# Convolution of k and v on half blocks, with their grids loaded twice and 12 transfers a head

**Profiler page.** How to read it: one execution, slowest core, us unless ns; L and a number is a source line. 1 busy time by engine, 2 the same in 40 slices (tenths; PEclk the granted TensorE clock), 3 DMA queues, 4 the chain that set the end, 5 groups by cost and what they waited for, 6 DMA issues and landing times. The chain is left out here.

```text
span 3243.1 us, 72706 instructions
## 1 busy us (share of the span) xinstructions
PE 3033.4 (94%) x28192; PEld 2067.9 (64%) x28192; DVE 1947.0 (60%) x3459; ACT 1396.7 (43%) x2097; POOL 1241.3 (38%) x848
## 2 busy tenths in 40 slices
PE   3999999999999996999999999999967999999999
PEld 1566565655666665888888888888853555555454
DVE  7665665656666553454455445445457788777773
ACT  2636455454636344554555554555412222222220
POOL 4133131404123124544544554554454443544430
PEclk9999999999999998999999999999968999999999
DMA  6585756666584558666676676676333333433331
GB/s 200 173 253 142 212 173 189 186 176 196 143 255 123 178 165 193 165 160 146 160 166 145 153 169 147 162 166 145 91 119 111 128 120 112 145 130 130 114 115 72
DMA packets 310029, 504.95 MB, mean 156 GB/s; under 512 B 20528, under 2 KB 203952, under 8 KB 297392
## 3 DMA queue, kind: packets, MB, share of 16 engines
q1 hardware_dynamic: 309680, 500.09, 55.3%
HBM read 277.06 MB, written 222.95 MB: 154 GB/s over the span
## 5 line engine op out<-in xcount | busy, mean ns | idle before, releaser
L1696 PE MATMUL bank<-o_XQ,o_w 128*128 128x512 f16 x2304 | 517.6, 383 | 4.3 <-POOL o_XQ L1346 4.0
L994 POOL TENSOR_TENSOR c_Xv<-c_Pv,c_Xv 128x1088 f16<-128x1088 f32 x128 | 275.5, 2186 | 542.2 <-ACT c_Xv L1012 542.2
L1696 PEld LDWEIGHTS bank<-o_XQ,o_w 128*128 128x128 f16 x2304 | 225.1, 98 | 274.1 <-issue 10.0
L116 PE MATMUL bank<-c_W5k,c_Xk 128*128 128x128 f16 x2048 | 354.0, 220 | 23.0 <-DVE c_Xk L1049 18.0
L116 PE MATMUL bank<-c_W5v,c_Xv 128*128 128x128 f16 x2048 | 352.1, 220 | 4.0 <-issue 4.0
L117 PE MATMUL bank<-c_W5k,c_Xk 128*128 128x128 f16 x2048 | 354.0, 220 | 0.0
L118 PE MATMUL bank<-c_W5k,c_Xk 128*128 128x128 f16 x2048 | 354.0, 220 | 0.0
L117 PE MATMUL bank<-c_W5v,c_Xv 128*128 128x128 f16 x2048 | 352.1, 220 | 0.0
L118 PE MATMUL bank<-c_W5v,c_Xv 128*128 128x128 f16 x2048 | 352.1, 220 | 0.0
L116 PE MATMUL bank<-d_XH,d_wqh 128*128 128x512 f16 x768 | 294.5, 384 | 29.8 <-DVE d_XL L523 12.5
L117 PE MATMUL bank<-d_XH,d_wql 128*128 128x512 f16 x768 | 294.1, 383 | 0.0
(11 more groups left out here) (179 smaller groups left out, 8136.4 us busy)
## 6 DMA issues: line engine op xcount, KB each, us to landing
grids<-d_G SPq DMA_DIRECT2D x48, 2312.0 KB, 12.0
c_Pk<-grids SPq DMA_DIRECT2D x32, 1156.0 KB, 8.5
c_Pv<-grids SPq DMA_DIRECT2D x32, 1156.0 KB, 13.6
c_Pq<-grids SPq DMA_DIRECT2D x32, 1156.0 KB, 17.6
d_X<-xp SPq DMA_DIRECT2D x32, 1024.0 KB, 13.5
d_XR<-xp SPq DMA_DIRECT2D x64, 512.0 KB, 4.3
x1a<-d_XR SPq DMA_DIRECT2D x64, 512.0 KB, 5.8
qconv<-c_Q SPq DMA_DIRECT2D x256, 128.0 KB, 6.5
```

The lines of the kernel that those rows point to most:

```text
L116: nc.tensor.matmul(out, wh, mh, start=start, stop=False)
L994: pool.tensor_tensor(rows_of_blocks(kind, odd, i, 1), grid_rows(kind, odd, i), rows_of_blocks(kind, odd, i, 0), ALU.subtract).then_inc(spl ...
L1696: ins = nc.tensor.matmul(ps(("c", i))[:], w1[:, tap * 2 + kt, mt * 128:(mt + 1) * 128], view(XQ[par], kt * PADW * PADW + (8 * n + tap // 3 ...
```

**Timings so far.**

| what | value |
|---|---|
| time, median of three | 3249.6 us |
| profiled execution | 3244.9 us, span 3243.1 us |
| TensorE busy (PE) | 3033.4 us, 94% |
| VectorE, ScalarE, GpSimd busy | 60%, 43%, 38% |
| convolution stage, first to last of its k, v, q matmuls | 1237.1 to 2362.9 us |
| 1500 to 1700 us: PE busy, granted clock, transfer engines' share, GB/s | 197.51 of 200 us, 0.99, 0.68, 158 |
| same stretch: VectorE, ScalarE, GpSimd busy | 96.25, 110.52, 103.10 us |
| bytes over all | 504.95 MB, 156 GB/s |

**Computes.**

```python
# layer 0, on the group-normalised x of 8 images, 256 channels, 64 x 64
qkv = _conv2d(x, w_qkv)                                  # 1x1, 256 -> 768 channels
agg = _conv2d(qkv, w_dw, groups=3 * td, pad=SCALE // 2)  # 5x5, each channel by itself
agg = _conv2d(agg, w_pw, groups=3 * HEADS)               # 1x1, 8 -> 8 within each of 3 x 32 groups
ms = jnp.concatenate([qkv, agg], axis=1)                 # 64 heads of 24: q, k, v of 8 each
q = jax.nn.relu(q)
k = jax.nn.relu(k)                                       # v gets a column of ones
kv = jnp.einsum('bgnd,bgne->bgde', k, v)
out = jnp.einsum('bgnd,bgde->bgne', q, kv)
out = out[..., :-1] / (out[..., -1:] + EPS)
x = x + _conv2d(out, w_proj)
# layer 1
x = x + _L1_conv_ref(_gn(x), weight, bias)               # 3x3, 256 -> 256, quantised to f16
```

**Change tried.** For k and v, two of the four block shifts become matmuls over 128 output columns and two become matmuls over 64 columns that write one half of the outputs. For this the grid tiles of k and v are loaded in two halves of 64 partitions, one of them one block column further, each with two pages (8 positions x 8 channels a page), so that every grid value is loaded twice. These tiles are held once and not twice (q keeps two buffers), so a load waits for the split of the head just before. The grid's four rows of positions are stored in reverse order, by four transfers. Kernels of k and v come in two transfers of 64 partitions each with half the columns, those of q in one; q is stored in two transfers per head in a layout with longer runs. That makes 12 transfers a head where there were 23. The third stage reads q with two transfers of 1 KB runs in place of one of 2 KB runs. ScalarE splits v, k, q of the next head after image pairs 0, 1, 2 (before: v, q, k), and VectorE's part for k comes after pairs 1 and 2.

```diff
                     place = (T % 2) * 2 + T // 2 if T < 4 else T
-                    sp.dma_start(dview(K.grids, place * (128 * POS * NB * GRID) + b * GRID,
-                                       (POS * NB * GRID, 128), (NB * GRID, POS), (1, GRID)),
-                                 view(G[T % 3], 0, (GRID, POS), (1, GRID))).then_inc(g_stored[T % 3].sem, 16)
+                    for ay in range(BLK):
+
+                        sp.dma_start(dview(K.grids, place * (128 * POS * NB * GRID) + b * GRID
+                                           + (BLK - 1 - ay) * BLK * NB * GRID,
+                                           (POS * NB * GRID, 128), (NB * GRID, BLK), (1, GRID)),
+                                     view(G[T % 3], ay * BLK * GRID, (GRID, BLK), (1, GRID)))\
+                            .then_inc(g_stored[T % 3].sem, 16)
...
     SHIFTS = ((0, 0), (0, 1), (1, 0), (1, 1))
+
+
+    HALVES = ((0, 0, 2, 0, 128), (1, 1, 0, 0, 128), (1, 0, 4, 0, 64), (0, 1, 0, 64, 64))
     with ExitStack() as st:
...
-        P = [{k: sb(f"P{k}{i}", [128, NB, GRID], f32) for k in KIND} for i in range(2)]
-        W5 = [{k: sb(f"W5{k}{i}", [128, 2 * TW], f16) for k in KIND} for i in range(2)]
+        P = {k: sb(f"P{k}", [128, 2, NB * GRID], f32) for k in KIND}
+        W5 = [{k: sb(f"W5{k}{i}", [128, 2 * TW if k == "q" else TW], f16) for k in KIND} for i in range(2)]
...
-        p_in = [{k: signal(f"p_in_{k}{i}", 1, 16) for k in KIND} for i in range(2)]
-        w_in = [{k: signal(f"w_in_{k}{i}", BLK, 16) for k in KIND} for i in range(2)]
-        q_stored = [signal(f"q_stored{i}", NB, 16) for i in range(2)]
+        p_in = {k: signal(f"p_in_{k}", 2, 16) for k in "kv"}
+        q_in = [signal(f"q_in{i}", 1, 16) for i in range(2)]
+        PARTS = {"k": 2, "v": 2, "q": 1}
+        w_in = [{k: signal(f"w_in_{k}{i}", PARTS[k], 16) for k in KIND} for i in range(2)]
...
         def rows_of_blocks(kind, odd, i, part):
 
-            half, dx = i // 2, i % 2
-            return view(X[odd][kind], ((half * 4 * 2 + part) * 2 + dx) * SHIFTED,
+            half, which = i // 2, i % 2
+            return view(X[odd][kind], ((half * 4 * 2 + part) * 2 + which) * SHIFTED,
                         (4 * SHIFTED, 4), (BLOCKS, GW), (1, BLOCKS))
 
         def grid_rows(kind, odd, i):
-            half, dx = i // 2, i % 2
-            return view(P[odd][kind], half * 4 * GRID + dx, (GRID, 4), (GW, GW), (1, BLOCKS))
+
+            half, which = i // 2, i % 2
+            at = odd * NB * GRID + which if kind == "q" else which * NB * GRID
+            return view(P[kind], at + half * 4 * GRID, (GRID, 4), (GW, GW), (1, BLOCKS))
+
+        def wait_grids(e, kind, odd, use, h):
+            if kind == "q":
+                e.wait_ge(q_in[odd].sem, q_in[odd].at(use, 0))
+            else:
+                e.wait_ge(p_in[kind].sem, p_in[kind].at(h, 1))
...
                 def load_kernels(odd, h, kind, again=True):
                     if again:
                         sp.wait_ge(full[kind].sem, full[kind].at(h - 2, PAIRS - 1))
-                    for a in range(BLK):
-                        sp.dma_start(W5[odd][kind][a * 32:(a + 1) * 32, :],
-                                     dview(K.kern5, (KIND[kind] * HEADS + h) * (32 * 2 * EROW) + (BLK - 1 - a) * 4 * D,
-                                           (2 * EROW, 32), (EHALF, 4), (1, TW // 2))).then_inc(w_in[odd][kind].sem, 16)
-
-                def load_grids(odd, h, kind, again=True):
+                    at = (KIND[kind] * HEADS + h) * (32 * 2 * EROW)
+                    if kind == "q":
+                        sp.dma_start(W5[odd]["q"][:], dview(K.kern5, at, (4 * D, BLK), (2 * EROW, 32), (EHALF, 4),
+                                                            (1, TW // 2))).then_inc(w_in[odd]["q"].sem, 16)
+                    else:
+                        for dx in range(2):
+                            sp.dma_start(W5[odd][kind][dx * 64:(dx + 1) * 64, :],
+                                         dview(K.kern5, at + (1 - dx) * EHALF + 2 * 4 * D,
+                                               (4 * D, 2), (2 * EROW, 32), (EROW, 2), (1, TW // 2)))\
+                                .then_inc(w_in[odd][kind].sem, 16)
+
+                def load_q(odd, h, again=True):
                     if again:
-                        sp.wait_ge(split[kind].sem, split[kind].at(h - 2, 3))
-                    sp.dma_start(P[odd][kind][:], dview(K.grids, (KIND[kind] * HEADS + h) * (D * POS * NB * GRID),
-                                                        (NB * GRID, POS), (POS * NB * GRID, D), (1, NB * GRID)))\
-                        .then_inc(p_in[odd][kind].sem, 16)
-
-                def store(odd, h):
-                    for b in range(NB):
-                        if b % 2 == 0:
-                            sp.wait_ge(done["q"].sem, done["q"].at(h, b // 2))
-                        sp.dma_start(dview(K.qconv, h * (D * POS * 2 * NBLK) + b * (2 * 128 * POS * 2 * NBLK),
-                                           (2 * NBLK, POS), (POS * 2 * NBLK, D), (1, 2 * NBLK)),
-                                     view(Q16[odd], b * 2 * NBLK, (1, 2 * NBLK))).then_inc(q_stored[odd].sem, 16)
+                        sp.wait_ge(split["q"].sem, split["q"].at(h - 2, 3))
+                    sp.dma_start(P["q"][:, odd, :], dview(K.grids, (KIND["q"] * HEADS + h) * (D * POS * NB * GRID),
+                                                          (NB * GRID, POS), (POS * NB * GRID, D), (1, NB * GRID)))\
+                        .then_inc(q_in[odd].sem, 16)
+
+                def load_halves(kind, h, again=True):
+                    if again:
+                        sp.wait_ge(split[kind].sem, split[kind].at(h - 1, 3))
+                    for dx in range(2):
+                        n = NB * GRID - dx
+                        sp.dma_start(P[kind][dx * 64:(dx + 1) * 64, :, 0:n],
+                                     dview(K.grids, (KIND[kind] * HEADS + h) * (D * POS * NB * GRID) + dx,
+                                           (NB * GRID, POS // 2), (POS * NB * GRID, D), (POS // 2 * NB * GRID, 2), (1, n)))\
+                            .then_inc(p_in[kind].sem, 16)
+
+                def store(odd, h, half):
+                    sp.wait_ge(done["q"].sem, done["q"].at(h, 2 * half + 1))
+                    sp.dma_start(dview(K.qconv, h * (D * POS * NB * 2 * NBLK) + half * (NB // 2 * 2 * NBLK),
+                                       (NB * 2 * NBLK, POS), (POS * NB * 2 * NBLK, D), (1, NB // 2 * 2 * NBLK)),
+                                 view(Q16[odd], half * (NB // 2 * 2 * NBLK), (1, NB // 2 * 2 * NBLK)))\
+                        .then_inc(q_stored[odd].sem, 16)
 
                 def body(sp, odd, h, following=True, further=True):
                     if following:
                         for kind in KIND:
                             load_kernels(1 - odd, h + 1, kind)
                     if further:
-                        for kind in KIND:
-                            load_grids(odd, h + 2, kind)
-                    store(odd, h)
+                        load_q(odd, h + 2)
+                    if further:
+                        load_halves("v", h + 2)
+                    store(odd, h, 0)
+                    if further:
+                        load_halves("k", h + 2)
+                    store(odd, h, 1)
 
                 for kind in KIND:
-                    load_grids(0, 0, kind, again=False)
+                    if kind == "q":
+                        load_q(0, 0, again=False)
+                    else:
+                        load_halves(kind, 0, again=False)
                     load_kernels(0, 0, kind, again=False)
-                for kind in KIND:
-                    load_grids(1, 1, kind, again=False)
+                load_q(1, 1, again=False)
+                load_halves("k", 1)
+                load_halves("v", 1)
...
-                            rows_high("vqk"[m], 1 - odd, hp + odd, h - 1)
+                            rows_high("vkq"[m], 1 - odd, hp + odd, h + 1, h - 1)
...
-                        if following and m >= 2:
-                            rows_low(1 - odd, h + 1, 2 * m - 4)
-                            rows_low(1 - odd, h + 1, 2 * m - 3)
+                        if following and m in (1, 2):
+                            rows_low(1 - odd, h + 1, 2 * m - 2)
+                            rows_low(1 - odd, h + 1, 2 * m - 1)
...
-                    def kernels(kind, dy, dx):
-                        return [view(W5[odd][kind], part * TW + (1 - dx) * (TW // 2) + (1 - dy) * 128, (1, 128))
+                    def kernels(dy, dx):
+                        return [view(W5[odd]["q"], part * TW + (1 - dx) * (TW // 2) + (1 - dy) * 128, (1, 128))
                                 for part in range(2)]
 
                     def conv_blocks(kind, m):
 
                         if m == 0:
-                            pe.wait_ge(w_in[odd][kind].sem, w_in[odd][kind].at(hp, BLK - 1))
```

(57 more changed lines are left out.)

**Forecast.** The prediction took the transfer queue as the new limit, about 33.5 us a head against 35.2, saving 54 us over 32 heads; 3249.6 less 55 gave 3195 us, range 3095 to 3295, with 0.62 for faster.

**After the run.** New time over old: 1.190, so slower.

The changed kernel takes 3872.3 us (median of 4 runs, 3847.7 to 3925.3) against 3246.6 us: 1.190 times the time before (95% interval 1.182 to 1.198), where 3195 us was predicted and 3295 was the top of the range.

What follows compares the result with a forecast made beforehand.

Steps and rivals of the forecast that it cites:

- 64 columns take about 28 ns: Convolution stage, TensorE: a 64-column matmul with fresh weights should take about 28 ns, against 56 ns for 128 columns.
- TensorE needs 29.8 us a head: Convolution stage: with 192 of 384 k and v matmuls 64 wide, TensorE saves 5.4 us a head from 35.2.
- the whole stage would lose 172 us: Convolution stage, 1126 us for 32 heads: the time that narrower matmuls would take off TensorE's work.
- 3085 was written: Whole kernel: the floor of 3085 us, reached if the transfer queue keeps up.
- the transfer queue becomes the limit: Convolution stage: grids 26.3 us, store 4.7, kernels 3 to 5; 34 to 36 us a head against TensorE's 29.8.
- some overlap: Convolution stage: loads overlapping stores should bring a head to about 33.5 us, 1.7 us less than before.
- the kernels cost 3 to 5 us: Convolution kernel loads, per head: five transfers with two thirds of the bytes, estimated at 3 to 5 us.
- The 8 us: Kernel loads before the change: 12 small transfers said to fill the queue some 8 us at 80 to 90 GB/s.
- The risk named for the other side: Half transfers at 190 GB/s: five blocks 31 us, 38 with the rest, kernel about 3330 us; slower overall given 0.28.
- ScalarE, VectorE and GpSimd do the same work as before: Convolution stage: these engines keep at most 20 us a head each, below TensorE's 29.8.
- forecast 54: Convolution stage: 1.7 us less a head, over 32 heads, is 54 us gained.

**Why the prediction was wrong.**

**The main cause of the loss is that the new transfers run on too few of the 16 transfer engines.** The half grids of k and v begin with a dimension of 8, the kernels of k and v with one of 2, those of q with one of 4, where all began with 16 or more before. With the grids laid out so that a half is one dimension of 64, and the kernels in transfers of 32 partitions, and all bytes, halves, buffers and orders of the changed kernel kept, the time fell from 3858 to 3346 us and the convolution stage from 1723 to 1154 us, 569 of the 596 us it had lost. The grids alone took the stage to 1256 us, the kernels alone to 1606 (one run each). The other way round, the kernel before with nothing changed but each grid loaded as two halves that begin with 8 became 2.5% slower (3324 us), at the same number of bytes. In the changed kernel 7 to 9 row transfers were open at once for 64% of the time, where it was 15 and more for most of the time before, and each 9.2 KB row took no longer (671 against 686 ns). An estimate from these: 512 half-grid rows of 0.64 us on 8 engines need 41 us a head; on 16 it would be 20.

Point by point:

- **That 64 columns take about 28 ns and TensorE needs 29.8 us a head: right.** It measured 30 ns, 29.5 us a head. That the whole stage would lose 172 us by this (a floor of 3078 us by that sum, where 3085 was written) was too much: the narrow matmuls put alone into the kernel before gave 104 us in the stage. TensorE then sits idle for 5% of the time, for no reason that the profile names.
- **That the transfer queue becomes the limit, with 34 to 36 us of queue a head: the direction was right, the size was wrong, and this is the step that failed.** The sum took the rate of the old grid loads, 225 GB/s, for the new ones. That rate was 16 engines at 14 GB/s each. The new access patterns kept the rate per engine and halved the engines for the half grids: about 140 GB/s, and about 53 us a head. Nothing in the rows of before told this; the diff did, by the first dimension of each pattern. The step from 34 to 36 us down to 33.5, for "some overlap", rested on no row either. With the spread repaired and the old order of the splits the transfers are 0.92 busy and a head mostly takes 31 to 35 us, so the bytes themselves were priced about right.
- **That the kernels cost 3 to 5 us in five transfers where they cost 8 in twelve: wrong in sign.** Twelve transfers of the new bytes, each beginning with 32, saved 117 us in the stage (1723 to 1606); with the grids repaired they saved 102 (1256 to 1154). Fewer transfers of the same bytes were slower: hardly ever were more than 6 of their 512 B rows open at once, and a head's kernels took 10.7 to 15.5 us from first row to last, against mostly 3.0 to 5.5 with twelve transfers and the grids repaired. The 8 us were misread too: at those 80 to 90 GB/s the transfer engines were only 0.3 to 0.4 busy, so the kernels did not fill the queue.
- **The risk named for the other side, that half transfers write 64 partitions at a time and come down to 190 GB/s: the wrong reason, and too small (3330 us).** With half grids still written to 64 partitions, but by 16 engines, the stage moved 208 to 226 GB/s (stretches of 200 us), and rows took 701 to 727 ns in the median against 686: at most 6% longer.
- **That ScalarE, VectorE and GpSimd do the same work as before and stay below TensorE: the amount was right, the timing not.** The changed order lets VectorE's splits of k run beside GpSimd's of q just before the k tile that TensorE needs: 5.86 us for two in place of 2.49. Once the spread was repaired, the old order alone took the kernel from 3346 to 3308 us, and from 3272 to 3185 us where half of k's and v's bytes were left out (ratios to before on each chip: 1.032 to 1.019, and 1.011 to 0.983). In the changed kernel itself two such splits take about 4.5 us, behind grids that are later still.
- **The price of the doubled bytes, once spread and order are right: 123 us**, from 3185 us with one of the two pages of k and v loaded to 3308 with both. It takes back nearly all of TensorE's gain, as was forecast in kind (the stage is then 10 us shorter than before, forecast 54). Both runs hold the grids of k and v in single buffers; what these add was not tried.

In one sum, for the stage: 1127 us before, less 132 by narrower matmuls, plus 122 for the second pages, plus 37 for the order, plus 569 for the spread, is 1723 us. The first step includes the other new transfers and the single buffers, which were not separated. The first stage adds its own price to the repair: with sixteen stores a grid in place of four it ends some 65 us later, so no kernel here that computes the whole result was faster than before.

The Trainium skill, "DMA: Bandwidth & Descriptors", section "Why a DMA increments its semaphore by 16 and not by 1", states the rule that separates the two sets of patterns: a transfer's engines are the largest number up to 16 that divides the slowest dimension of both sides. The 7 to 9 rows open at once in place of 16 agree with it here.

**What to carry to other kernels.**

Read the slowest dimension of every new transfer on both sides before its bytes. Loads cut in half so that they begin with 8 moved about 140 GB/s here and not 225, and twelve small transfers merged into five that begin with 2 or 4 cost 102 to 117 us more. A transfer share near one half (0.55 here), with engines waiting for loads, can mean a queue that is full on some engines and idle on others; count how many records are open at once before reading the average as room. Before work is moved between engines in time, look at which two of them will then run their two-operand splits at once, and at who waits for what stands behind.

**What the runs showed of the hardware that was not expected.**

- An issue can hold up the whole sync queue: that of two 64 KB transfers took 24.75 us in the changed kernel, and the longest single one 34 us, where the median is about 0.6 us. With every transfer of the stage over 16 engines no issue from 1400 to 2300 us took over 2 us.
- VectorE's subtraction of 128x1088 takes 1.28 us alone and up to 3.27 us beside GpSimd's, and GpSimd's goes from 2.19 to as much as 3.26 us. The Trainium skill, "SBUF — State Buffer", section "SBUF: two separate sides", describes a port pair that both share and that one holds for a whole instruction, when VectorE reads two SBUF inputs while GpSimd reads SBUF too. These times agree with it: neither passes 3.47 us, the sum of both alone.
- In the kernel with one page and the new order, TensorE waited 2.2 us in each of 21 heads, and in 14 of them a stretch of 3 us or more at the lower clock level followed, so the wait cost more than its length; in the changed kernel the mean granted clock over the stage was about 0.8.
- With the spread repaired and the old order of the splits, and the transfer engines 0.92 busy (both pages) and not 0.64 (one page), TensorE's waits without a named cause grew from 17 to 77 us in 700 us.
